# A new order of stages for four fused layers, and one more wait in the ternary layer

### Which function is being tuned?

```python
x = x + _L0_xattn_ref(_layernorm(x), ctx, ctx, mask, ...)   # 16 heads of 16, softmax
x = x + _L0_ffn_ref(_layernorm(x), w_gate, w_up, w_down)    # 256 -> 704 -> 256
x = x + _L1_xattn_ref(_layernorm(x), ctx, ctx, ...)         # 4 heads of 64, gated decay
x = x + _L1_ffn_ref(_layernorm(x), weight)                  # Hadamard, 4 bit, ternary
...
def fp4_linear(x, w):                                       # every product of _L0_ffn
    return einsum('bsk,nk->bsn', fp4_quant_dequant(x), fp4_quant_dequant(w))
h = silu(fp4_linear(x, w_gate)) * fp4_linear(x, w_up);  y = fp4_linear(h, w_down)
...
scale = clip(max(abs(xh), -1), 1e-5) / 7                    # _L1_ffn, xh = x @ H
xq = clip(round(xh / scale), -8, 7) * scale;  y = xq @ ternary(weight).T
```

### What does the change do?

The tables that make `ORDER` list their stages in another order, and `quant4` of VectorE, which writes the integers `qi`, waits for the addition on GpSimd that reads the `qi` of the batch before. In the odd template `maxima` for the following unit is gone, and stands at the head of the even template. No instruction but that wait is added or taken away.

```diff
@@ -73,53 +73,52 @@
 
 UNIT = (
     (
-        ("wturn", "b", -1), ("attend", "w", 0), ("mchain", "w", 1), ("lift", "w", 0), ("ln1s", "b", 2),
-        ("maxima", "w", 1), ("wscale", "b", 0), ("project", "w", 3), ("ln1a", "b", 2), ("leave", "w", 0),
-        ("xbias", "b", 2), ("xt", "b", 2), ("split", "w", 3),
+        ("maxima", "w", 0), ("wturn", "b", -1), ("attend", "w", 0), ("mchain", "w", 1), ("wscale", "b", 0),
+        ("lift", "w", 0), ("ln1s", "b", 2), ("project", "w", 3), ("maxima", "w", 1), ("xbias", "b", 2),
+        ("ln1a", "b", 2), ("leave", "w", 0), ("xt", "b", 2), ("split", "w", 3),
     ),
     (
-        ("attend", "w", 0), ("mchain", "w", 1), ("maxima", "w", 1), ("split", "w", 3), ("lift", "w", 0),
-        ("project", "w", 3), ("leave", "w", 0), ("wgrid", "b", 0), ("turn0", "b", 0), ("values", "b", 1),
-        ("out0", "b", 0),
+        ("attend", "w", 0), ("mchain", "w", 1), ("split", "w", 3), ("lift", "w", 0), ("project", "w", 3),
+        ("leave", "w", 0), ("wgrid", "b", 0), ("turn0", "b", 0), ("values", "b", 1), ("out0", "b", 0),
     ),
 )
 
 PAIR = (
-    ("gateup0", "p", 1), ("gateup3", "p", 1), ("hscale", "p", 0), ("gateup1", "p", 1), ("xscale", "p", 3),
-    ("hturn", "p", -1), ("hgrid", "p", 0), ("xturn", "p", 2), ("down", "p", -1), ("xgrid", "p", 3),
-    ("gateup2", "p", 1),
+    ("xgrid", "p", 2), ("hscale", "p", 0), ("gateup1", "p", 1), ("gateup0", "p", 1), ("hturn", "p", -1),
+    ("xscale", "p", 3), ("xturn", "p", 2), ("hgrid", "p", 0), ("down", "p", -1), ("gateup2", "p", 1),
+    ("gateup3", "p", 1),
 )
 
 BATCH = (
-    ("ln3s", "b", 1), ("decay1", "b", 0), ("scores0", "b", 0), ("decay2", "b", 0), ("centre", "b", -1),
-    ("turnq", "b", -2), ("scores1", "b", 0), ("ln3a", "b", 1), ("last", "b", -2), ("gather0", "b", 0),
-    ("x3turn", "b", 1), ("norm", "b", -1), ("scores2", "b", 0), ("decay3", "b", 0), ("gates", "b", 1),
-    ("gatelog", "b", 1), ("heads0", "b", 0), ("gather1", "b", 0), ("norm2", "b", -1), ("scores3", "b", 0),
-    ("gaterows", "b", 1), ("heads1", "b", 0), ("gather2", "b", 0), ("ln4s", "b", -1), ("mtops", "b", 1),
-    ("gatecols", "b", 1), ("gather3", "b", 0), ("heads2", "b", 0), ("spread", "b", -1), ("heads3", "b", 0),
-    ("quant4", "b", -1), ("decay0", "b", 1),
+    ("decay1", "b", 0), ("ln3s", "b", 1), ("scores0", "b", 0), ("turnq", "b", -2), ("decay2", "b", 0),
+    ("centre", "b", -1), ("scores1", "b", 0), ("ln3a", "b", 1), ("gather0", "b", 0), ("last", "b", -2),
+    ("x3turn", "b", 1), ("decay3", "b", 0), ("scores2", "b", 0), ("norm", "b", -1), ("gates", "b", 1),
+    ("heads0", "b", 0), ("gatelog", "b", 1), ("gather1", "b", 0), ("norm2", "b", -1), ("scores3", "b", 0),
+    ("gaterows", "b", 1), ("ln4s", "b", -1), ("heads1", "b", 0), ("gather2", "b", 0), ("gatecols", "b", 1),
+    ("gather3", "b", 0), ("spread", "b", -1), ("heads2", "b", 0), ("heads3", "b", 0), ("mtops", "b", 1),
+    ("decay0", "b", 1), ("quant4", "b", -1),
 )
 
 ENDING = (
-    ("decay", (3, 1)), ("scores", (3, 0)), ("decay", (3, 2)), ("centre", 2), ("turnq", 1),
-    ("scores", (3, 1)), ("norm", 2), ("last", 1), ("gather", (3, 0)), ("decay", (3, 3)),
-    ("scores", (3, 2)), ("norm2", 2), ("heads", (3, 0)), ("gather", (3, 1)), ("scores", (3, 3)),
-    ("ln4s", 2), ("heads", (3, 1)), ("gather", (3, 2)), ("heads", (3, 2)), ("gather", (3, 3)),
-    ("spread", 2), ("heads", (3, 3)), ("centre", 3), ("quant4", 2), ("norm", 3), ("turnq", 2),
-    ("norm2", 3), ("last", 2), ("ln4s", 3), ("spread", 3), ("quant4", 3), ("turnq", 3), ("last", 3),
+    ("decay", (3, 1)), ("scores", (3, 0)), ("turnq", 1), ("centre", 2), ("scores", (3, 1)), ("decay", (3, 2)),
+    ("gather", (3, 0)), ("norm", 2), ("last", 1), ("scores", (3, 2)), ("decay", (3, 3)), ("norm2", 2),
+    ("gather", (3, 1)), ("heads", (3, 0)), ("scores", (3, 3)), ("ln4s", 2), ("heads", (3, 1)),
+    ("gather", (3, 2)), ("heads", (3, 2)), ("gather", (3, 3)), ("spread", 2), ("heads", (3, 3)), ("centre", 3),
+    ("quant4", 2), ("turnq", 2), ("norm", 3), ("norm2", 3), ("ln4s", 3), ("spread", 3), ("last", 2),
+    ("quant4", 3), ("turnq", 3), ("last", 3),
 )
 
 FIRST = (
-    ("ln1s", 0), ("ln1a", 0), ("xt", 0), ("split", 0), ("ln1s", 1), ("project", 0), ("project", 1),
-    ("masks", 0), ("masksT", 0), ("split", 1), ("ln1a", 1), ("xbias", 1), ("xbias", 0), ("values", 0),
-    ("krows", 0), ("xt", 1), ("attend", -1), ("mchain", 0), ("maxima", 0), ("project", 2), ("split", 2),
+    ("ln1s", 0), ("ln1a", 0), ("split", 0), ("split", 1), ("xt", 0), ("project", 0), ("ln1s", 1),
+    ("project", 1), ("masksT", 0), ("masks", 0), ("ln1a", 1), ("xbias", 0), ("xbias", 1), ("values", 0),
+    ("krows", 0), ("attend", -1), ("mchain", 0), ("xt", 1), ("maxima", 0), ("project", 2), ("split", 2),
 )
 
 SECOND = (
-    ("attend", 7), ("lift", 7), ("wturn", 3), ("ln2", 0), ("leave", 7), ("xscale", 0), ("ln2", 1),
-    ("turn0", 3), ("xgrid", 0), ("out0", 3), ("xscale", 1), ("xgrid", 1), ("xturn", 0), ("gateup", (0, 0)),
-    ("xscale", 2), ("gateup", (0, 1)), ("xturn", 1), ("gateup", (0, 2)), ("ln2", 2), ("xgrid", 2),
-    ("gateup", (0, 3)),
+    ("attend", 7), ("wturn", 3), ("lift", 7), ("ln2", 0), ("xscale", 0), ("leave", 7), ("xgrid", 0),
+    ("ln2", 1), ("turn0", 3), ("xscale", 1), ("xgrid", 1), ("out0", 3), ("xturn", 0), ("ln2", 2),
+    ("xscale", 2), ("gateup", (0, 2)), ("gateup", (0, 1)), ("gateup", (0, 0)), ("gateup", (0, 3)),
+    ("xgrid", 2), ("xturn", 1),
 )
 
 THIRD = {
@@ -133,10 +132,12 @@
         ("ln3a", 0),
     ),
     5: (
-        ("x3turn", 0), ("gates", 0), ("gatelog", 0), ("gaterows", 0), ("mtops", 0),
+        ("mtops", 0), ("x3turn", 0), ("gates", 0), ("gatelog", 0), ("gaterows", 0),
     ),
     7: (
-        ("gatecols", 0), ("decay", (0, 0)), ("scores", (0, 0)), ("decay", (0, 1)), ("gather", (0, 0)),
+        ("gatecols", 0), ("decay", (0, 0)), ("decay", (0, 1)), ("scores", (0, 0)), ("gather", (0, 0)),
+    ),
+    8: (
         ("heads", (0, 0)),
     ),
 }
@@ -1265,6 +1266,8 @@
                 step(ins)
                 step(dve.tensor_scalar(sx, sx, 1e-5, 1.0 / 7.0, ALU.max, ALU.mult))
                 step(dve.reciprocal(rx, sx))
+                if b >= 1:
+                    dve.wait_ge(y_ready, b)
                 for t in range(TB):
                     ins = dve.tensor_scalar(qi[:, t, :], src[t // 2][:, t % 2, :], rx[:, t:t + 1], MAGIC, ALU.mult, ALU.add)
                     if t % 2 == 1:
```

### What does the profiler show before the change?

The page is one execution under the profiler, slowest core; times in us unless marked ns, Lnnn a source line. Parts: engine busy times, 40 slices in busy tenths (PEclk is TensorE's granted clock), DMA queues, the critical chain, the costliest instruction groups (busy, mean ns, idle before and its releaser), DMA issues.

```text
span 664.5 us, 6993 instructions
## 1 busy us (share of the span) xinstructions
PE 487.9 (73%) x2262; PEld 299.5 (45%) x2262; DVE 459.0 (69%) x854; ACT 197.3 (30%) x371; POOL 230.9 (35%) x153
## 2 busy tenths in 40 slices
PE   4539587777879779687867998487978777589523
PEld 2324345345446446355544555345444543355422
DVE  3785865877477677999999955433476585767844
ACT  2204251432333442112112126222455144142200
POOL 2491511233031023545535542540044225316130
PEclk9779999979889999988978999689899778879857
DMA  8797367066233000000060000000030300000000
GB/s 305 174 243 199 85 130 165 4 130 141 66 95 59 21 1 0 0 1 1 0 127 0 1 0 1 0 0 1 0 64 0 64 0 32 1 0 32 1 32 32
DMA packets 30741, 36.71 MB, mean 55 GB/s; under 512 B 12040, under 2 KB 25800, under 8 KB 29128
## 3 DMA queue, kind: packets, MB, share of 16 engines
q1 hardware_dynamic: 30688, 36.01, 22.8%
HBM read 27.42 MB, written 8.59 MB: 54 GB/s over the span
## 4 chain that ended last, share of the span: by engine, by line
DVE 33%; PE 25%; POOL 5%; issue 4%; ACT 3%; DMA 1%; DVEq 0%; POOLq 0%; ACTq 0%
DVE arena L1030 4%; PE out_bank L1609 3%; PE dve_bank L1557 3%; PE dve_bank L1599 3%; DVE arena L1031 3%; DVE arena L1028 3%; PE act_bank L1575 2%; PE dve_bank L1346 2%; DVE small L1019 2%; DVE arena L1192 2%; DVE arena L1098 2%; DVE arena L1119 2%; DVE arena L901 1%; PE act_bank L1327 1%; PE dve_bank L1536 1%
## 5 line engine op out<-in xcount | busy, mean ns | idle before, releaser
L675 ACT ACTIVATE arena<-act_bank 128x512 f32<-128x512 f32 (+2 forms) x72 | 33.9, 499 | 111.8 <-PE act_bank L1327 59.3
L576 POOL TENSOR_TENSOR arena<-arena,small 128x1408 f32<-128x1408 f32 (+2 forms) x19 | 40.0, 2104 | 75.0 <-DVE small L1023 75.0
L961 DVE TENSOR_REDUCE arena<-dve_bank 128x4 f32<-128x512 f32 x64 | 42.4, 688 | 31.2 <-PE dve_bank L1380 30.7
L1536 PE MATMUL dve_bank<-wuT,arena 128*128 128x352 f32 x128 | 47.1, 493 | 20.4 <-DVEq L1122 20.4
L1599 PE MATMUL dve_bank<-arena 128*128 128x512 f32 (+3 forms) x128 | 47.6, 506 | 16.4 <-DVE arena L1192 14.6
L1557 PE MATMUL dve_bank<-wdT,arena 128*128 128x256 f32 x192 | 52.4, 421 | 8.6 <-DVEq L1122 7.0
L1327 PE MATMUL act_bank<-ident,arena 128*128 128x128 f32 x128 | 20.8, 315 | 44.2 <-DVE arena L901 38.5
L585 POOL TENSOR_TENSOR arena<-arena,small 128x1408 f32<-128x1408 f32 (+2 forms) x19 | 37.7, 1982 | 43.8 <-DVE arena L1052 29.9
L528 POOL TENSOR_TENSOR rstd<-vpe,nhalf 128x4 f32<-128x4 f32 x16 | 17.4, 1087 | 97.5 <-DVE vpe L894 97.3
L722 ACT ACTIVATE arena<-act_bank 128x512 f32<-128x512 f32 x64 | 34.9, 597 | 54.2 <-PE act_bank L1389 53.0
L1557 PEld LDWEIGHTS dve_bank<-wdT,arena 128*128 128x128 f32 x192 | 36.6, 204 | 23.4 <-issue 14.3
(11 more groups left out here) (194 smaller groups left out, 1053.1 us busy)
## 6 DMA issues: line engine op xcount, KB each, us to landing
k_parts<-arena SPq DMA_DIRECT2D x8, 384.0 KB, 2.6
q_parts<-arena SPq DMA_DIRECT2D x8, 384.0 KB, 3.1
arena<-k_parts SPq DMA_DIRECT2D x24, 128.0 KB, 4.0
arena<-k_parts SPq DMA_DIRECT2D x8, 384.0 KB, 5.5
arena<-q_parts SPq DMA_DIRECT2D x8, 384.0 KB, 7.2
xres<-in_x SPq DMA_DIRECT2D x4, 512.0 KB, 9.2
ctxT<-in_ctxT SPq DMA_DIRECT2D x4, 512.0 KB, 10.1
arena<-q_parts SPq DMA_DIRECT2D x8, 256.0 KB, 8.0
```

The source lines that it names most:

```text
L576: pool.tensor_tensor(blocks(xs), blocks(src), bc(recip, nb, BLK), ALU.mult).then_inc(q_scaled, 1)
L675: act.activation(dst, src, ACT.Copy).then_inc(act_read, 1)
L961: dve.tensor_reduce(mx[:, kt, t, 4 * g:4 * g + 4], bank()[:, :].rearrange("p (h k) -> p h k", h=4), AX.X, ALU.max).then_inc(dve_read, 1)
L1536: mm = pe.matmul(dst[:, 0:FC], xqT[p % 2][:, k, t * P:(t + 1) * P], wT[:, k, c * FC:(c + 1) * FC], start=(k == 0), stop=(k == KD - 1))
```

### What were the times without the change?

| | before |
|---|---|
| time, median of 3 runs (lowest to highest) | 665.2 us (664.37 to 666.75) |
| profiled execution, time / span | 666.39 / 664.5 us |
| granted TensorE clock, mean | 0.889 |
| PE / PEld busy | 487.9 (73%) / 299.5 us (45%) |
| DVE / ACT / POOL busy | 459.0 (69%) / 197.3 (30%) / 230.9 us (35%) |

### Did it help?

New time over old: 0.9734, so faster.

| | before | after |
|---|---|---|
| time, median of 4 runs each (lowest to highest) | 665.98 us (664.37 to 670.21) | 649.22 us (645.71 to 650.75) |
| ratio, 95% interval | | 0.9734 (0.9698 to 0.977) |
| profiled execution, time / span | 666.39 / 664.5 us | 649.32 / 647.4 us |

The kernel is 16.8 us faster. The page after: the span, the busy times and the 40 slices, of 16.2 us now.

What follows compares the result with a forecast made beforehand. The quantised feed-forward stage was taken as bound by VectorE, partly held by GpSimd; elsewhere engine order set the pace. Feed-forward, ending, batch stage and maxima: 665.2 - 9 - 3.5 - 1.5 + 1.5 = 652.7, said 653 us, range 642 to 663.

Steps and rivals of the forecast that it cites:

- The feed-forward term: Feed-forward stage: gateup instructions hidden behind GpSimd's hgrid and hscale save 1.3 to 2 us in some seven iterations; 9 us taken.
- discount for TensorE: Feed-forward stage: 9 taken from 9 to 14 us, since TensorE must deliver gateup3 in time and will be nearly as full.
- The ending: Kernel's end: L1282 (1.65 us) and L645 (2.34 us) no longer precede the last batch's power; gain 3.5 us.
- The batch stage: Batch stage: decay3 ahead of norm on GpSimd may give 1 or 2 us; 1.5 us in the sum.
- the transfers of `maxima`: Attention: maxima of every even w leaves after out0; 0 to 1 us lost at each of three places, about 1.5 us.

### Why was the prediction right, and where it was not?

**The main cause.** The kernel became faster, from 666.0 to 649.2 us, because VectorE stood idle inside its own instructions less often. Before, `xgrid` came directly behind `down`, while GpSimd worked on `hgrid`: VectorE's two tensor_scalar operations on 128x512 took 2.85 and 2.69 us, each ending 0.28 us behind the GpSimd operation beside it. The second of them in the trace before, between two `down` (L1137):

```profile
299.87 0.68 DVE L1137 TENSOR_TENSOR xres<-dve_bank,xres 128x512 f32<-128x512 f32 x1
...
303.34 2.65 POOL L585 TENSOR_TENSOR arena<-arena,small 128x1408 f32<-128x1408 f32 x1
303.58 2.69 DVE L1030 TENSOR_SCALAR arena<-arena 128x512 f32<-128x512 f32 x1
...
321.27 0.68 DVE L1137 TENSOR_TENSOR xres<-dve_bank,xres 128x512 f32<-128x512 f32 x1
```

With the first of the two GpSimd operations cut to 16 columns, in the old order, VectorE's first operation was held by the other alone (2.57 us), and its second, with GpSimd idle, took 0.43 us; in one run, the kernel took 653.5 us. The new table of the feed-forward layer alone brought the kernel before to 650.9 us (ratio 0.9772, 0.9738 to 0.9807); putting only `xgrid` back behind `down` in the kernel after cost 9.8 us (659.0 us) and brought back the 2.85 us.

The page "SBUF — State Buffer" of the Trainium skill, section "Who interferes with whom", says that `tensor_scalar` can take the port pair that VectorE shares with GpSimd, and that the later of the two then stands until the other is done. This case agrees: 2.85 and 2.69 us beside GpSimd, 0.43 us without. The same section says that an instruction with at most one input in SBUF, outside those modes, does not meet GpSimd; the `gateup` product, with one input in SBUF and one in PSUM, took 0.52 us beside a running GpSimd operation, which agrees.

**The feed-forward term: right in kind, too small.** The prediction put two `gateup` instructions into GpSimd's `hgrid` and one behind `hscale`, 1.3 to 2 us in each of seven pairs, and took 9 us, with a discount for TensorE. The new table alone was worth 15.2 us. The count of what is hidden holds where nothing else disturbs the pair: from one `down` to the next it fell from 21.40 to 19.27 us, 2.1 us. Of that, 1.39 us came back when `xgrid` alone was put behind `down` again (20.66 us), the two `gateup`; the other 0.74 us fits the third, as the first operations of `xscale`, which now stand behind it, took 1.81 instead of 2.54 us.

What was too small is the sum. The first to the eighth `down` lie 8.7 us closer (five of the seven distances 1.7 to 4.9 us shorter, two that hold the start of the batch stage 2.4 and 3.0 us longer), and the stretch ahead of the first `down`, which the prediction left out, became 4.7 us shorter. The discount for TensorE was for something real, VectorE waited 9.8 instead of 1.5 us for `gateup`'s products, but it did not eat the gain. By parts: about 10 us is the place of `xgrid`, by the run with it put back, and the first operations of `xscale`, beside GpSimd's `hscale`, are 3.7 us shorter in sum (14.9 to 11.2 us); what that second part is worth was not run alone. One row was misread on the way: the same operation on 128x1408 took 0.83 us, it was said, with GpSimd busy on less. GpSimd did begin an operation beside it, 0.16 us later, and it was this one that stood: 1.57 us, against 1.06 us where VectorE only waited for it.

**The ending: right in kind, too large.** The prediction took 3.5 us for moving the last but one batch's `last` behind the final layer norm. It brought 2.0 us (from the addition of the third batch to the end 53.6 us before, 51.6 us after). The step that failed: GpSimd's addition of 2.34 us was counted as exposed, but in the trace before it ran at 638.25 us beside VectorE's statistics, on which the power waits as well:

```profile
638.26 1.41 DVE L889 BATCH_NORM_STATS2 stat<-xres 128x6 f32<-128x256 f32 x4
...
640.11 0.51 DVE L894 TENSOR_SCALAR vpe<-mv 128x4 f32<-128x4 f32 x1
640.70 1.02 POOL L528 TENSOR_TENSOR rstd<-vpe,nhalf 128x4 f32<-128x4 f32 x1
```

Only VectorE's own 1.65 us of `last` and some 0.3 us stood in the way, by which the addition held the last of these operations (0.51 us, against 0.17 us after the change). The added wait cost nothing: the addition that it waits for had ended 1.75 us before the first write.

**The batch stage: a gain for another reason, and larger.** The prediction gave 1.5 us to `decay3` ahead of `norm` on GpSimd. The three batches gained 5.3 us, and not by that: with `decay3` put back the kernel took 646.6 us, no more than the 649.2 us of the kernel after. VectorE's own list has `norm2`, which waits for the same power, ahead of the product that needs the triangle. What counted, as far as the runs go, was `scores2` ahead of `norm` on VectorE: in the third batch it follows `last` by 0.75 instead of 4.6 us, and with `norm` put back ahead of it the kernel took 653.3 us. The intervals of these two kernels overlap, but from the addition in the first batch's `norm2` to that in the second's it was 47.5 to 50.7 us in the five traces with `scores2` first and 52.7 to 55.8 us in the four with `norm` first. TensorE's clock does not explain that: with `norm` put back the mean granted clock of this stretch was 0.85 (55.3 us), after the change 0.80 (50.7 us). The other moves of the batch tables were not run alone.

**Attention: the cost sat elsewhere.** The prediction gave 1.5 us to the transfers of `maxima`, which now start later. The rest of attention as changed costs nothing: with the old start and all else new, the last `mchain` came at 222.25 us, against 224.2 us before and 227.8 us after, and 224.2 to 228.2 us in all four traces with the old attention. What cost was the new start, which the prediction did not price at all: with the old one back the kernel took 643.3 us, 5.9 us less. In the trace the flags that let the engines into attention came at 33.24 instead of 23.50 us, and the first `mchain` starts at 49.2 to 49.6 us in the traces with the new start, at 39.7 to 41.8 us in those with the old one; that this is the whole mechanism is argued from the traces, since the table was put back as one.

**What stays open.** The feed-forward table alone (-15.2 us), the batch tables alone (-10.7 us) and the start (+5.9 us) add up to -20.0 us, and the change gave -16.8 us. That the forecast of 653 us came within 4 us of it is in part luck: two gains were larger than predicted, and a cost that was not predicted took some of them back. The other tables were not run alone. A part of the difference may lie in TensorE's clock: two kernels with the same order in the batches, the one after and the one with `xgrid` put back, took 50.7 and 47.6 us from the second to the third batch's gates, with mean granted clocks of 0.80 and 0.89.

### What carries over to other kernels?

Busy time of VectorE may be standing time: compare one instruction's duration with the same shape elsewhere in the trace, and where it ends with a GpSimd operation, move something that reads PSUM into that place. Before pricing a move on one engine, look whether another engine's list has a wait for the same event ahead of the consumer; if so, the move is worth nothing. And price every table that a change reorders: here the quiet one at the start took back over a third of what the main one gave (5.9 of 15.2 us).

### What did the runs show of the hardware that was not expected?

GpSimd holds even the smallest VectorE instructions: the first line of `norm`, on 128x16, took 2.37 us in the third batch of the kernel before, while GpSimd's addition of 2.35 us ran, and 0.18 us in another batch. And the same order of instructions was granted different clocks when only its start moved. The windows view from the second batch's gates to the third's, in the kernel after and then in the one with `xgrid` put back behind `down`: stretch, length, then busy us (and instructions) of PE, PEld, DVE, ACT, POOL, then granted TensorE clock, DMA share, GB/s.

```profile
502.80:553.50 50.70, 39.73 (x154) 25.31 (x153) 37.82 (x81) 19.64 (x34) 18.27 (x15) 0.80 0.14 32
```

```profile
513.90:561.50 47.60, 36.63 (x154) 22.60 (x153) 37.66 (x81) 19.54 (x34) 18.25 (x15) 0.89 0.15 34
```

TensorE was granted a mean between its two levels (1.2 and 2.4 GHz) of 0.80 of the full one in the first and 0.89 in the second, and the first is 3.1 us longer with the same 154 matmuls; ahead of both it had run a stretch at the full clock (32.5 and 32.6 us at 1.00). So a gain found in one stage can be given back in a later one, and a few us between two orders are no proof of the order.
